# A four-layer graph network on one core: the second layer's rows stored token-major and added behind the last layer's turn, its score columns taken into an earlier product, one root for two norms

### What is the reference?

```python
def _layernorm(x, axis=-1, eps=1e-05):
    m = jnp.mean(x, axis=axis, keepdims=True)
    v = jnp.var(x, axis=axis, keepdims=True)
    return (x - m) / jnp.sqrt(v + eps)
# x: (16, 512, 128), adj: (16, 512, 512)
x = _layernorm(x + _L0_gnn_ref(x, adj, ...))   # aggregate, two dense layers
x = _layernorm(x + _L1_gnn_ref(x, adj, ...))   # convolutions, messages, a GRU: its result is x2
x = _layernorm(x + _L2_gnn_ref(x, adj, ...))   # attention, batch norm, elu: its result is x3
x = _layernorm(x + _L3_gnn_ref(x, adj, ...))   # attention on x3
...
# _L2: h_prime = einsum('bij,bjo->bio', att, Wh); return elu(_bn(h_prime, g3, b3))
# _L3:
    h = jnp.einsum('bnd,ed->bne', hidden, W_w) + W_b
    a1, a2 = (a_w[:Dh], a_w[Dh:])
    e = h @ a1
    f = h @ a2
    logits = e[:, :, None] + f[:, None, :] + a_b[0]
    u = mask * jnp.exp(logits)
    a = u / jnp.sum(u, axis=2, keepdims=True)
    h_prime = jnp.einsum('bnm,bmd->bnd', a, h)
```

### What does the change do?

The second layer's rows x2 are stored as they are, with the tokens on the partitions. Their turn on TensorE and the copy on ScalarE are left out. In the last layer only the elu is turned; x2 is then added to it in PSUM on VectorE, and the sum of relu and smaller-of-1-and-exp moves to GpSimd in two instructions. The scores of the last layer are linear in x3, so the part of x2 is computed as two more columns of the product that ends the second layer (kept as E34) and added to the scores of the elu in the last layer. The variances of the norm of batch s+2 (kind 3) and of batch s-1 (kind 4) are made by one instruction (for indices r from 3 to 15; outside them one kind alone) at the end of VectorE's slot, and GpSimd takes their roots with one instruction in the next slot.

```diff
 # second layer
+        E34 = sb("E34", [P, B, C, 2])
...
             def store_x2(b):
-                sp.wait_ge(s_x2T, b + 1)
-                sp.dma_start(x2_dram[b], x2T).then_inc(s_x2st, 16)
+                sp.wait_ge(s_ln2, C * (b + 1))
+                sp.dma_start(x2_dram[b], x2k[:].rearrange("p c d -> p (c d)")).then_inc(s_x2st, 16)
...
-            def x2_t(b):
-                act.wait_ge(s_x2t, b + 1)
-                act.copy(x2T, bank[6 if isinstance(b, int) and b == B - 1 else 5][:]).then_inc(s_x2T, 1)
...
-            def turn_x2(b):
-                pe.wait_ge(s_ln2, C * (b + 1))
-                turn4(bank[6 if isinstance(b, int) and b == B - 1 else 5], flat(x2k)).then_inc(s_x2t, 1)
...
-            return bank[7][:, c * (D + 2):(c + 1) * (D + 2)] if c < C - 1 else bank[1][:, 0:D + 2]
+            return bank[7][:, c * (D + 4):(c + 1) * (D + 4)] if c < C - 1 else bank[1][:, 0:D + 4]
...
             def keep_scores(b, c, c1, src, root):
-                dve.tensor_tensor(E12[:, b, c:c1], src[:, :, D:], root.broadcast_to((P, c1 - c, 2)),
-                                  ALU.mult).then_inc(s_ec, 1)
+                for dst, at in ((E34, D + 2), (E12, D)):
+                    ins = dve.tensor_tensor(dst[:, b, c:c1], src[:, :, at:at + 2], root.broadcast_to((P, c1 - c, 2)),
+                                            ALU.mult)
+                ins.then_inc(s_ec, 1)
 # last layer, GpSimd
-            def layer_sum(b):
-                pool.wait_ge(s_elu, 2 * b + 1)
-                pool.wait_ge(s_xl[b % 2], 16 * (b // 2 + 1))
-                pool.tensor_tensor(posi[b % 2], posi[b % 2], x2f[b % 2], ALU.add).then_inc(s_sum, 1)
-
-            def root_3(b):
-                pool.wait_ge(s_v3, b + 1)
-                pool.tensor_tensor(root3[:, b, :], var3[:, b, :], power[:, :], ALU.pow).then_inc(s_rt3, 1)
+            def layer_out(b):
+                pool.wait_ge(s_elu, 2 * (b + 1))
+                if b > 1:
+                    pool.wait_ge(s_ef, b - 1)
+                pool.tensor_scalar(expo[b % 2], expo[b % 2], 1.0, None, ALU.min).then_inc(s_neg, 1)
+                pool.wait_ge(s_neg, b + 1)
+                pool.tensor_tensor(y3T[b % 2], expo[b % 2], posi[b % 2], ALU.add).then_inc(s_y3f, 1)
+
+            def roots(r):
+                pool.wait_ge(s_v34, r + 1)
+                n0, n1 = kinds(r)
+                pool.tensor_tensor(root34[:, r, n0:n1], var34[:, r, n0:n1],
+                                   power[:, :].rearrange("p (n c) -> p n c", n=1).broadcast_to((P, n1 - n0, C)),
+                                   ALU.pow).then_inc(s_rt34, 1)
 
             def norm_4(b):
-                pool.wait_ge(s_v4, b + 1)
-                pool.tensor_tensor(root4[:, b, :], var4[:, b, :], power[:, :], ALU.pow).then_inc(s_rt4, 1)
...
-                pool.tensor_tensor(a4[:, b, :], mv4k[:, b, :, 0], root4[:, b, :], ALU.mult).then_inc(s_rt4, 1)
-                pool.wait_ge(s_rt4, 3 * b + 2)
-                pool.tensor_tensor(nb4[:, b, :], zero4[:, :], a4[:, b, :], ALU.subtract).then_inc(s_rt4, 1)
...
                 for c in range(C):
-                    pool.tensor_scalar(outk[b % 2][:, c, :], y4[b % 2][:, c, :], root4[:, b, c:c + 1],
-                                       nb4[:, b, c:c + 1], ALU.mult, ALU.add).then_inc(s_n4, 1)
+                    pool.tensor_scalar(outk[b % 2][:, c, :], y4[b % 2][:, c, :], of_4(mv34, b)[:, c, 0:1],
+                                       of_4(root34, b)[:, c:c + 1], ALU.subtract, ALU.mult).then_inc(s_n4, 1)
 
             def slot(s, has):
-                if has(s + 1):
-                    root_3(s + 1)
+                if 0 <= s + 1 < NORMED:
+                    roots(s + 1)
+                if has(s - 2) and s - 2 < B - 1:
+                    norm_4(s - 2)
                 if has(s + 3):
-                    layer_sum(s + 3)
-                if has(s - 2):
-                    norm_4(s - 2)
+                    layer_out(s + 3)
 # last layer, VectorE
-            def layer_out(b):
...
-                dve.scalar_tensor_tensor(out=y3T[b % 2], in0=expo[b % 2], scalar=1.0, in1=posi[b % 2],
-                                         op0=ALU.min, op1=ALU.add).then_inc(s_y3f, 1)
+            def layer_sum(b):
+                dve.wait_ge(s_y3t, b + 1)
+                dve.wait_ge(s_xl[b % 2], 16 * (b // 2 + 1))
+                dve.tensor_tensor(bank[Y3[b % 4]][:], bank[Y3[b % 4]][:], x2f[b % 2], ALU.add).then_inc(s_sum, 1)
...
+            def variances(r):
+                n0, n1 = kinds(r)
+                if n1 > 1:
+                    dve.wait_ge(s_mv3, C * (r + 1))
+                if n0 < 1:
+                    dve.wait_ge(s_mv4, C * (r - 2))
+                dve.tensor_scalar(var34[:, r, n0:n1], mv34[:, r, n0:n1, :, 1], LN_EPS, None, ALU.add).then_inc(s_v34, 1)
 
             def scores_3(b):
-                dve.wait_ge(s_rt3, b + 1)
+                dve.wait_ge(s_rt34, b + 1)
                 dve.wait_ge(s_ef, b + 1)
-                dve.tensor_tensor(q3[:, b].rearrange("p k c -> p c k"),
-                                  bank[7][:, 0:2 * C].rearrange("p (c k) -> p c k", k=2),
-                                  root3[:, b, :].rearrange("p (c a) -> p c a", a=1).broadcast_to((P, C, 2)),
+                dve.tensor_tensor(E34[:, b], bank[7][:, 0:2 * C].rearrange("p (c k) -> p c k", k=2), E34[:, b],
+                                  ALU.add).then_inc(s_e3, 1)
+                dve.wait_ge(s_e3, b + 1)
+                dve.tensor_tensor(q3[:, b].rearrange("p k c -> p c k"), E34[:, b],
+                                  of_3(root34, b).rearrange("p (c a) -> p c a", a=1).broadcast_to((P, C, 2)),
                                   ALU.mult).then_inc(s_q, 1)
...
             def slot(s, has):
                 if has(s - 1):
                     weights(s - 1)
-                if has(s + 2):
-                    layer_out(s + 2)
                 if has(s + 1):
                     scores_3(s + 1)
...
                 if has(s - 1):
                     stats_4(s - 1)
                 if has(s + 2):
+                    layer_sum(s + 2)
                     stats_3(s + 2)
+                if 0 <= s + 2 < NORMED:
+                    variances(s + 2)
```

More of the change, by code:

```diff
@@ L183, in build @@
         xsum = sb("xsum", [P, 2, C])
-        ET = sb("ET", [B * C, P])
         dj = sb("dj", [P, C, B])
@@ L198, in build @@
         l2w = sb("l2w", [P, D])
-        l2wt = sb("l2wt", [P, D + 2])
+        l2wt = sb("l2wt", [P, D + 4])
         l3w = sb("l3w", [P, D])
@@ L212, in build @@
         half_b = sb("half_b", [P, 2])
-        v34 = sb("v34", [P, 2])
         ec = sb("ec", [P, 2])
@@ L240, in build @@
         c1w = sb("c1w", [P, N + 2 * PAD])
-        x2T = c1w[:, PAD:PAD + N]
+        middle = c1w[:, PAD:PAD + N]
         whk = sb("whk", [P, C, D])
@@ L246, in build @@
         l3m = sb("l3m", [P, D + 1])
-        v34c = sb("v34c", [P, 2])
+        E34 = sb("E34", [P, B, C, 2])
         def norm_tiles(name):
@@ L282, in build @@
         rrec = sb("rrec", [P, C])
-        h0T = x2T
+        h0T = middle
         c1d = hidT[:, :, 0:L]
+        ET = hidT[0:B * C, 0, 0:P]
+        v34c = l2wt[:, D + 2:]
         xcT = trT
@@ L353, in build @@
         s_ln2 = sem("s_ln2")
-        s_x2t = sem("s_x2t")
-        s_x2T = sem("s_x2T")
         s_wh = sem("s_wh")
@@ L441, in build @@
         s_ef = sem("s_ef")
+        s_neg = sem("s_neg")
         s_bs3 = sem("s_bs3")
         s_mv3 = sem("s_mv3")
-        s_v3 = sem("s_v3")
-        s_rt3 = sem("s_rt3")
+        s_v34 = sem("s_v34")
+        s_rt34 = sem("s_rt34")
+        s_e3 = sem("s_e3")
         s_q = sem("s_q")
@@ L457, in build @@
         s_mv4 = sem("s_mv4")
-        s_v4 = sem("s_v4")
-        s_rt4 = sem("s_rt4")
         s_n4 = sem("s_n4")
@@ L509, in build @@
         posi = [flat3(msg), Sx[:, :]]
-        expo = [x2T, ebc[0][:, :]]
+        expo = [middle, ebc[0][:, :]]
         y3T = [AT[:, i, :] for i in (0, 1)]
@@ L527, in per_batch, with kinds, of_3, of_4 @@
             return t.rearrange("p (b c) -> p b c", b=B)
-        mv3k, var3, root3, rF, nb3, q3 = carve(PTs[1], (2 * B * C, B * C, B * C, B * C, B * C, 2 * B * C))
-        mv4k, var4, root4, a4, nb4, eE = carve(PTs[2], (2 * B * C, B * C, B * C, B * C, B * C, B * C))
+        NORMED = B + 3
+        mv34, var34 = carve(PTs[1], (NORMED * 2 * C * 2, NORMED * 2 * C))
+        root34, rF, nb3, eE, q3 = carve(PTs[2], (NORMED * 2 * C, B * C, B * C, B * C, 2 * B * C))
         fw, bn3, bn4 = carve(tzT, (3 * B * C, 2 * C * 6, 2 * C * 6))
-        mv3k, mv4k = (t.rearrange("p (b c k) -> p b c k", b=B, k=2) for t in (mv3k, mv4k))
+        mv34 = mv34.rearrange("p (r n c k) -> p r n c k", n=2, c=C, k=2)
+        var34, root34 = (t.rearrange("p (r n c) -> p r n c", n=2, c=C) for t in (var34, root34))
+        def kinds(r):
+            return (0 if r > 2 else 1), (2 if r < B else 1)
+        def of_3(t, b):
+            return t[:, b, 1]
+        def of_4(t, b):
```

(116 more changed lines are left out.)

### What did one profiled run look like?

One profiled execution on the slowest core, in us unless ns is written; L12 is line 12 of the kernel. 1 busy time (PEld: TensorE's weight loads), 2 busy tenths in 40 slices (PEclk: granted clock), 3 DMA queues, 4 the chain that ended last, 5 costly groups with the idle time before them and its releaser, 6 DMA issues.

```text
span 804.7 us, 15602 instructions
## 1 busy us (share of the span) xinstructions
PE 778.5 (97%) x4629; PEld 623.4 (77%) x4629; DVE 628.7 (78%) x1859; ACT 458.6 (57%) x907; POOL 418.7 (52%) x505
## 2 busy tenths in 40 slices
PE   9899999999999999999999998989899999999995
PEld 7788888788788788788788887878767767666662
DVE  5668768768768768768778777597899999578995
ACT  1354454554544454454455454258899997388883
POOL 0345335336335345344344444261877776259996
PEclk9999999999999999999999999999999999999998
DMA  8020230230230230330320300063534334234422
GB/s 263 27 78 28 80 105 16 89 104 13 91 104 4 100 104 0 104 103 2 104 96 9 104 26 1 27 223 115 201 92 117 99 97 143 93 105 133 143 80 66
DMA packets 50865, 70.19 MB, mean 87 GB/s; under 512 B 3792, under 2 KB 22032, under 8 KB 50704
## 3 DMA queue, kind: packets, MB, share of 16 engines
q1 hardware_dynamic: 50400, 69.65, 26.5%
q10 hardware_dynamic: 432, 0.15, 0.2%
HBM read 52.98 MB, written 16.81 MB: 87 GB/s over the span
## 4 chain that ended last, share of the span: by engine, by line
PE 86%; POOL 4%; issue 4%; DVE 4%; ACT 2%; POOLq 0%; DVEq 0%; ACTq 0%
PE bank L1705 28%; PE bank L1709 11%; PE bank L1710 11%; PE bank L1711 11%; PE wide L1705 6%; PE bank L1973 3%; PE wide L1711 2%; PE wide L1709 2%; PE wide L1710 2%; PE bank L1715 2%; PE bank L1986 2%; PE wide L1715 2%; PE wide L1986 1%; PE wide L1820 1%; POOL zT L857 1%
## 5 line engine op out<-in xcount | busy, mean ns | idle before, releaser
L1709 PE MATMUL bank<-c_hi,conv_hi 128*128 128x256 f32 x416 | 123.1, 296 | 1.2 <-POOL c_lo L737 1.2
L1710 PE MATMUL bank<-c_lo,conv_hi 128*128 128x256 f32 x416 | 117.2, 282 | 0.0
L1711 PE MATMUL bank<-c_hi,conv_lo 128*128 128x256 f32 x416 | 117.1, 281 | 0.0
L743 POOL TENSOR_TENSOR AT_lo<-AT,AT_hi 128x512 fp32r<-128x512 f32 x64 | 82.1, 1307 | 66.8 <-ACT AT_hi L935 66.8
L1709 PEld LDWEIGHTS bank<-c_hi,conv_hi 128*128 128x128 f32 x416 | 78.7, 189 | 8.2 <-issue 7.3
L1710 PEld LDWEIGHTS bank<-c_lo,conv_hi 128*128 128x128 f32 x416 | 78.7, 189 | 0.7
L1711 PEld LDWEIGHTS bank<-c_hi,conv_lo 128*128 128x128 f32 x416 | 78.7, 189 | 0.0
L857 POOL TENSOR_SCALAR zT<-AT,c,d 128x512 f32<-128x512 f32 x62 | 55.8, 905 | 20.9 <-PE bank L1973 11.1
L1355 DVE SCALAR_TENSOR_TENSOR nT<-trT,ghT 128x512 f32<-128x512 f32 x16 | 11.1, 691 | 71.1 <-ACT trT L990 71.1
L726 POOL TENSOR_TENSOR x_lo<-x1T,x_hi 128x512 fp32r<-128x512 f32 x16 | 21.6, 1348 | 79.3 <-ACT x1T L931 79.3
L1705 PE MATMUL bank<-adj,xk 128*128 (+1 forms) x128 | 58.5, 599 | 0.0
(11 more groups left out here) (381 smaller groups left out, 2298.8 us busy)
## 6 DMA issues: line engine op xcount, KB each, us to landing
adj<-adj_t SPq DMA_DIRECT2D x23, 1024.0 KB, 7.0
xk<-x_tok SPq DMA_DIRECT2D x16, 256.0 KB, 2.8
xT<-x_fm SPq DMA_DIRECT2D x16, 256.0 KB, 2.9
x_dram<-c1w SPq DMA_DIRECT2D x16, 256.0 KB, 2.1
wh_dram<-whk SPq DMA_DIRECT2D x16, 256.0 KB, 2.1
ebc<-ei_dram SPq DMA_DIRECT2D x16, 256.0 KB, 3.4
whk<-wh_dram SPq DMA_DIRECT2D x16, 256.0 KB, 2.6
hp_dram<-nT SPq DMA_DIRECT2D x16, 256.0 KB, 2.0
```

The lines of the kernel that those rows point to most:

```text
L743: pool.tensor_tensor(ATp[1][:, c, :], AT[:, c, :], ATp[0][:, c, :].bitcast(F32), ALU.subtract).then_inc(s_al, 1)
L1709: pe.matmul(out_, w[0], x[0], start=start, stop=False)
L1710: pe.matmul(out_, w[0], x[1], start=False, stop=False)
L1711: return pe.matmul(out_, w[1], x[0], start=False, stop=stop)
```

### How fast was the old version?

| | |
|---|---|
| time, median of 3 | 808.08 us |
| the profiled execution | 806.6 us, span 804.7 us |
| TensorE (PE) busy | 778.5 us, 97% |
| VectorE (DVE) busy | 628.7 us, 78% |
| ScalarE (ACT) busy | 458.6 us, 57% |
| GpSimd (POOL) busy | 418.7 us, 52% |
| chain that ended last | PE 86%, POOL 4%, issue 4%, DVE 4%, ACT 2% |

### What was predicted before the run?

TensorE was taken to bound the second layer's iterations, and a VectorE ring of about 6.4 us a slot the last layer. 808.1 - 6.5 + 10 + 1.5 - 0.5 = 812.6 us; predicted 812.5, range 803 to 819.

### What happened to the run time?

Change in run time: +3.2%.

The kernel with the change takes 833.15 us (median of 6 runs, 831.45 to 834.85), 25.3 us more than the 807.87 us of the kernel before on the same chips. The ratio is 1.0318, 95% interval [1.0304, 1.0333]. The forecast was 812.5 us with a range of 803 to 819.

The account below looks back on a forecast made before the run.

Parts of the forecast that it names:

- VectorE's 0.69 us sum: Last layer: this sum moves from VectorE to GpSimd, and another of about that length comes in its place on VectorE.
- The ring through VectorE and the root: Last layer: VectorE's slot becomes about 6.4 us, 0.75 over TensorE's; thirteen slots with both norms add about 10 us.
- The eight-element root: GpSimd, last layer: one element takes 0.57 us, four take 1.06, so eight were estimated at 1.7 us.
- The gain in the iterations: Second layer, TensorE: one turn of 0.44 us fewer per batch, less the added columns; gain about 6.5 us.
- the wider product: Second layer, TensorE: four more columns on four products of 130 cost some 0.4 us in all.
- The start of the last layer: About 1.5 us longer: minimum, sum and a second sum in a row before the first root.
- The end of the layer: Last layer's end: about 0.5 us shorter, with the two small GpSimd steps.
- The way to "faster" named in the forecast: Last layer: eight-element root hardly dearer than four, ring under TensorE's 5.66 us; about 801 us; chance of faster 0.27.

### Why was the prediction wrong?

The direction was right and the size was not: forecast +4.4 us (812.5 from 808.1), measured +25.3.

**The main cause is GpSimd's slot in the last layer, for which the forecast had no term.** (A slot is one round of the last layer, in which each engine does its share for its batches.) The forecast moved VectorE's 0.69 us sum to GpSimd and went on with VectorE's ring alone, though GpSimd had been busy for 9.26 of 10 us. After the change GpSimd works without a pause for 7.69 us a slot, where the slot had been 5.74: root 1.67, norm 3.15, minimum 1.49, sum 1.26. Two of these were new costs. The fused minimum-and-sum took VectorE 0.69 us; on GpSimd it became a minimum of 1.49 and a sum of 1.26 us (a sum of that size had been there before). And the norm's four instructions went from 0.45 to 0.80 us each when their two operations changed from multiply-then-add to subtract-then-multiply. Both are shown by runs: with minimum and sum back on VectorE as one instruction the kernel took 815.44 us instead of 833.15 and the slot 6.51, so 17.7 of the 25.3 us went with that load, 13.3 of them in the twelve middle slots; with the norm's operations alone exchanged, on the same operands, it took 823.57 and the slot 6.66. The Trainium skill, page "GPSIMD Engine Reference", section "Engine selection", puts an elementwise add, multiply or maximum of a tile on VectorE rather than on GpSimd. The trace agrees for the add: 1.26 us for the sum alone on GpSimd, 0.69 for minimum and sum together on VectorE.

**The ring through VectorE and the root is there, near the size forecast (6.4 us a slot), but it is not the only limit of that size.** This ring is the chain from VectorE's last variance of a slot through GpSimd's root to VectorE's scores in the next slot, and on to its next variance. With less load on GpSimd the slot stops at 6.51 to 6.66 us in four runs, whichever part of the load is taken off. With minimum and sum back on VectorE, VectorE waited 0.7 us for the root in each slot, and the twelve slots that hold both norms took 78.1 us, 9.6 more than before; the forecast had put 10 for thirteen. The eight-element root was sized well (estimated 1.7, measured 1.67 us). But with two roots of four elements in its place, all else as in that run, the twelve slots took 77.8 us and the time did not fall (815.97 us). So the longer root, to which the forecast laid most of the cost, is not what the time hangs on: behind the wait for the root lies another of nearly the same length, for ScalarE. From the variances to the factors (the small products that follow ScalarE's exponential of the scores) VectorE needs about 2.9 us before the change and with two roots after it. What both chains share, by the rows, is the place of the exchanged instruction. The 0.69 us that left VectorE had stood ahead of that wait for ScalarE, where it fitted into the waiting time; the sum of 0.70 us that came in stands behind the turn, in the stretch from the factors to the next variances, where VectorE never waits: 2.80 us before, 3.47 with the sum. The forecast had no term for ScalarE's chain and called the two instructions equal because they are equally long. No run moved that sum alone, so its share is read from these rows and not shown by an experiment.

**The gain in the iterations was too large in the sum.** One turn of x2 fewer for each batch on TensorE was forecast at 6.5 us. Fifteen iterations went from 460.2 to 455.0 us, 0.35 each, near the 0.44 for the turn less the wider product (two more columns, not four as the forecast counted, and 1.07 instead of 1.05 us for a batch); 1.3 us were lost again in the last iteration, and by the first product of the third layer 2.4 us were left. In that stretch ScalarE waited 1.9 us for a transfer of the third layer's rows (0.5 before), but 0.4 in two runs that edited only the last layer, so this part differs from kernel to kernel without an edit there; why stays open.

**The start of the last layer was forecast 1.5 us longer and got 6.4 us longer.** Minimum and sum cost 2.75 us for each of the first batches, in a row with the first roots. TensorE, busy for 2.97 of 5 us there, then ran at a granted clock of 0.50 (1.2 GHz) for 10 us. About 3 of the 6.4 us go with that clock: with only the norm's operations exchanged, which changes nothing ahead of the first norm, the granted clock was 0.66 for 5 us and then 1.00, and the start took 24.2 us instead of 27.2 (before the change 20.8). The other 3.4 us are still more than was forecast. The end of the layer was forecast 0.5 us shorter and did not move (18.2 and 18.3 us from the last batch's root).

The way to "faster" named in the forecast, that the ring fits under TensorE's 5.66 us a slot, came true in no kernel that was run with the change or a part of it: none had an average slot under 6.4 us, against 5.74 before.

### What carries over to other kernels?

Work that is moved needs a term on the engine that receives it: add up that engine's slot from its rows, with the rows for the same operations and not only the same shape. What an instruction costs depends on where in its engine's row it stands: here one of 0.69 us stood in a wait, and one of the same length behind the wait made the stretch 0.67 us longer. And when one wait is shortened, look for the next that ends just ahead of it, before the gain is counted.

### What did the runs show of the hardware that was not expected?

GpSimd's time for one scalar instruction depends on the pair of operations: 128x128 took 448 ns as multiply-then-add and 800 ns as subtract-then-multiply on the same operands; 128x512 took 615 ns as multiply-then-add and 1,490 ns as a minimum alone.

GpSimd can hold up VectorE. In the kernel after, VectorE's product of two 128x4 tiles in SBUF (L1663) takes 1.02 us instead of 0.16 where it meets GpSimd's sum, and both end together (start us, us, what):

```profile
743.86 0.18 DVE L1661 RECIPROCAL tzT<-tzT 128x4 f32<-128x4 f32 x1
744.07 1.02 DVE L1663 TENSOR_TENSOR tzT<-tzT,PT 128x4 f32<-128x4 f32 x1
```

GpSimd's sum ran from 743.80 to 745.07, this product from 744.07 to 745.09. The Trainium skill, page "SBUF — State Buffer", section "SBUF: two separate sides", states that an operation of VectorE with two SBUF inputs and one of GpSimd that reads SBUF take the ports that they share in turn, each for its whole instruction. The trace agrees for GpSimd's sum. It differs for its slow forms: with the sum back on VectorE, such an instruction of VectorE (the first of its two factors, 128x4) took 0.15 us in the midst of GpSimd's 0.79 us subtract-then-multiply, and in the kernel before the third weight took 0.16 us within a root of 1.01 us. With the norm as multiply-then-add the second factor took about 0.31 us instead of 0.16 and ended with GpSimd's instruction. So the fast form, which gave GpSimd 1.4 us back, cost VectorE 0.15 us in its ring; with the sum on VectorE the slot was 6.64 us with it and 6.51 without.
